# Where the squares of a LayerNorm are summed, and the order of VectorE's steps in the last stage of a fused post-LN block

**Trace summary.** How to read it: one execution, slowest core, us unless ns; L and a number is a source line. 1 busy time by engine, 2 the same in 40 slices (tenths; PEclk the granted TensorE clock), 3 DMA queues, 4 the chain that set the end, 5 groups by cost and what they waited for, 6 DMA issues and landing times.

```text
span 303.8 us, 5068 instructions
## 1 busy us (share of the span) xinstructions
PE 289.7 (95%) x1907; PEld 254.7 (84%) x1907; DVE 197.4 (65%) x352; ACT 184.7 (61%) x245; POOL 112.8 (37%) x178
## 2 busy tenths in 40 slices
PE   8999898999999999999999999999999999999980
PEld 4788766666769999999999999999998887888880
DVE  2679988997868977898776786504135445344362
ACT  1966558988998967976986979251144452312210
POOL 4000003343344988898788600000033333322321
PEclk9999999999999999999999999999999999999995
DMA  6999999999999301111110111119237785443222
GB/s 225 398 355 356 378 383 288 252 262 224 206 190 199 89 19 37 35 37 35 37 41 32 52 55 35 54 36 245 103 131 257 239 272 203 169 167 140 105 120 97
DMA packets 28480, 49.77 MB, mean 164 GB/s; under 512 B 2464, under 2 KB 11936, under 8 KB 28448
## 3 DMA queue, kind: packets, MB, share of 16 engines
q1 hardware_dynamic: 23392, 40.53, 39.1%
q0 software_dynamic: 4352, 8.39, 15.4%
q10 hardware_dynamic: 704, 0.46, 0.5%
HBM read 36.79 MB, written 12.58 MB: 163 GB/s over the span
## 4 chain that ended last, share of the span: by engine, by line
PE 80%; SPq 7%; DVE 4%; DMA 3%; ACT 2%; issue 2%; POOL 0%; DVEq 0%; ACTq 0%
PE acc L560 20%; PE acc L562 20%; PE acc L561 20%; PE acc L543 5%; PE acc L489 4%; DMA w<-in_w2d 3%; PE acc L464 2%; SPq L275 2%; PE acc L499 2%; PE acc L465 2%; PE acc L466 2%; SPq L279 1%; SPq L274 1%; PE acc L431 1%; PE acc L476 1%
## 5 line engine op out<-in xcount | busy, mean ns | idle before, releaser
L560 PE MATMUL acc<-lin,zz 128*128 128x256 f32 (+2 forms) x424 | 130.2, 307 | 0.3 <-issue 0.3
L562 PE MATMUL acc<-lin,zz 128*128 128x256 f32 (+2 forms) x424 | 129.8, 306 | 0.0
L561 PE MATMUL acc<-lin,zz 128*128 128x256 f32 (+2 forms) x424 | 129.6, 306 | 0.0
L560 PEld LDWEIGHTS acc<-lin,zz 128*128 128x128 f32 x424 | 80.0, 189 | 4.6 <-issue 0.5
L561 PEld LDWEIGHTS acc<-lin,zz 128*128 128x128 f32 x424 | 80.2, 189 | 4.0
L562 PEld LDWEIGHTS acc<-lin,zz 128*128 128x128 f32 x424 | 80.1, 189 | 4.1
L725 ACT ACTIVATE leaf<-planes,lut,flip 128x1024 f32<-128x1024 uint8 x56 | 67.4, 1238 | 1.3 <-DVE dest L999 1.3
L999 DVE COPY_PREDICATED leaf<-planes,leaf 128x1024 f32<-128x1024 uint8 x32 | 43.6, 1362 | 12.6 <-ACT leaf L725 11.8
L1394 POOL DMA_DIRECT2D z<-in_xr x16 | 19.5, 1220 | 70.9 <-ACT z L707 69.4
L828 ACT ACTIVATE junk<-rows,cols 128x1024 bf16<-128x1024 f32 x15 | 17.2, 1150 | 39.6 <-POOL cols L1368 39.6
L1366 POOL TENSOR_TENSOR cols<-cols 128x1 f32<-128x1 f32 x15 | 9.0, 603 | 74.6 <-DVE rows L1119 74.6
(11 more groups left out here) (110 smaller groups left out, 438.3 us busy)
## 6 DMA issues: line engine op xcount, KB each, us to landing
z<-in_xt SPq DMA_DIRECT2D x16, 512.0 KB, 9.4
z<-in_xr POOLq DMA_DIRECT2D x16, 512.0 KB, 8.7
out_rows<-rows SPq DMA_DIRECT2D x15, 512.0 KB, 2.9
out_rows<-parts SPq DMA_DIRECT2D x32, 128.0 KB, 1.7
rows<-out_rows SPq DMA_DIRECT2D x16, 256.0 KB, 2.7
w<-in_w1d SPq DMA_DIRECT2D x7, 512.0 KB, 9.2
off_band<-in_mask_rest SPq DMA_DIRECT2D x8, 448.0 KB, 4.4
w<-in_w2d SPq DMA_DIRECT2D x3, 584.0 KB, 9.0
```

Of the source, the lines that this page charges most:

```text
L560: nc.tensor.matmul(bank, hi, w_hi, start=k == 0, stop=False)
L561: nc.tensor.matmul(bank, hi, w_lo, start=False, stop=False)
L562: last = nc.tensor.matmul(bank, lo, w_hi, start=False, stop=k == KB - 1)
```

**Old kernel.**

| | before |
|---|---|
| median of 3 runs | 306.03 us |
| profiled execution: time, span | 305.57 us, 303.8 us |
| TensorE busy (share of the span) | 289.7 us (95%) |
| VectorE busy | 197.4 us (65%) |
| ScalarE busy | 184.7 us (61%) |
| GpSimd busy | 112.8 us (37%) |
| TensorE's share of the chain of waits that ended last | 80% |
| mean granted TensorE clock | 0.989 |

**Computes.**

```python
attn = jnp.einsum('ds,td->st', w1, w2) * sparse_mask
y = jax.nn.gelu(jnp.einsum('bds,st->bdt', x, attn) + b2, approximate=False)
x = _layernorm(x + y)                        # first LayerNorm
e = jnp.linalg.norm(x, axis=-1)
y_l = jnp.einsum('bsi,oi->bso', x, dequant(qweight, lut4, 4))
y_h = jnp.einsum('bsi,oi->bso', x, dequant(qweight, lut8, 8))
y = jnp.where((e > 64)[..., None], y_h, y_l) + bias
x = _layernorm(x + y)                        # second LayerNorm
```

**Patch.** Only group 0 (tiles 0 to 3) keeps its Gram matrices. For groups 1 to 3, in the last stage, VectorE puts high and low part of z together again (`make_whole`, 128x1024 at a time), ScalarE squares that in place, VectorE adds the four squared pairs and folds the two halves (`add_squares`, `fold_squares`), and TensorE sums over the partitions with four matmuls against a column of ones (`group_squares`). VectorE copies the four columns (`read_sums`) and GpSimd works out rstd for the group. Group 1 is worked on between the sweeps and the last stage, group 2 beside tiles 2 to 6, group 3 beside tiles 7 to 10; their column sums stand behind the matmuls of tiles 1, 7 and 11. The test for tokens of norm over 64 is done by group and not once. VectorE's order in the last stage becomes first half's bias, second half's bias, normalise tile j - 1, where the second and third were exchanged before. The steps of the decoding are dealt out anew over the two sweeps: 28 in the first and 37 in the second, where it was 32 and 33.

```diff
     STATS_AHEAD = 2
+    GRAM_TILES = PER_GROUP
+    SQUARE_BANK = {1: 5, 2: 6, 3: 7}
+    SQUARES_BEHIND = {1: 1, 7: 2, 11: 3}
+    STATISTICS_BEHIND = {2: 1, 7: 2, 11: 3}
+    HIGH_BEHIND = {4: 0, 5: 1, 9: 2, 12: 3}
+    SUM_STEPS = {2: ((2, 0),), 3: ((2, 1),), 4: ((2, 2), (2, 3)), 5: ((2, 4), (2, 5)), 6: ((2, 6), (2, 7)),
+                 7: ((3, 0), (3, 1)), 8: ((3, 2), (3, 3)), 9: ((3, 4), (3, 5)), 10: ((3, 6), (3, 7))}
     LAST_PAIR = KB - 2
     LAST = TILES - 1
-    FLAG_BEHIND = LAST - 4
+    FLAG_BEHIND = LAST - 2
     LATE = (LAST_PAIR, LAST_PAIR + 1)
...
     FIRST_Z = [((1, 0), (1, 1)), ((1, 2),), ((1, 3),)] + [((2 + n // PAIRS, n % PAIRS),) for n in range(2 * PAIRS)] + [()] * 5
-    FIRST_STEPS = [2, 2, 2, 1, 2, 2, 2, 1, 2, 2, 2, 2, 3, 2, 3, 2]
-    SECOND_STEPS = [2] * 15 + [3]
+    FIRST_STEPS = [2, 2, 2, 1, 1, 2, 1, 2, 1, 2, 2, 2, 2, 2, 2, 2]
+    SECOND_STEPS = [3, 2, 2, 3, 2, 2, 2, 3, 2, 2, 2, 3, 2, 2, 2, 3]
     BESIDE = (0, 2, 1, 3, 5, 4, 6)
...
         parts = at("parts", 160.25, [8, WIDE], f32)
+        whole = [at(f"whole{n}", kib, [2, GROUP], f32) for n, kib in enumerate((160.25, 196.3125, 164.28125))]
+        square_sum = at("square_sum", 194.3125, [GROUP], f32)
         leaf = at("leaf", 168.3125, [4, D], f32)
...
         eye = eye2[:, P:2 * P]
+        WHOLE_STEPS, WHOLE_IN = (0, 1, 2, 4), (0, 1, 2, 1)
         UNIT_BANKS, GRAM_BANKS, SUM_BANK = (4, 5, 6, 7, 0, 1, 2, 3), (4, 5), 7
...
         gram_done, squares_read = sem("gram_done"), sem("squares_read")
-        var1, rstd1 = sem("var1"), sem("rstd1")
+        mean1, var1, rstd1 = sem("mean1"), sem("var1"), sem("rstd1")
+        whole_made, squared1, squares_added = (sem(n) for n in ("whole_made", "squared1", "squares_added"))
         mean2, squared2, var2_made, rstd2_made = (sem(n) for n in ("mean2", "sq2", "var2m", "rstd2m"))
...
                 elif b == KB - 1:
-                    pe.wait_ge(squares_read, TILES)
+                    pe.wait_ge(squares_read, GRAM_TILES)
                 elif b > 1:
...
+            def group_squares(g):
+                pe.wait_ge(squares_added, PAIRS * g)
+                for c in range(PER_GROUP):
+                    last = nc.tensor.matmul(acc[:, SQUARE_BANK[g], c:c + 1], square_sum[:, c * P:(c + 1) * P], one_col,
+                                            start=True, stop=True)
+                last.then_inc(gram_done, 1)
+
             for j in range(STATS_AHEAD):
...
             for j in range(TILES):
-                if STATS_AHEAD <= j + 1 < TILES:
+                if STATS_AHEAD <= j + 1 < GRAM_TILES:
                     tile_squares(j + 1)
...
                     linear_part(j, 2, 2).then_inc(tile_done, 1)
+                if j in SQUARES_BEHIND:
+                    group_squares(SQUARES_BEHIND[j])
             pe.wait_ge(bad_made, 1)
...
                     if m < TILES + 8:
-                        act.wait_ge(var1, 4 * (m - 8) + 1)
+                        act.wait_ge(mean1, m - 7)
                 width = QUARTER if q else WIDE
...
                                      accum_out=off_sum[:, b:b + 1]).then_inc(off_summed, 1)
+
+            def square_whole(g, r):
+                n = PAIRS * (g - 1) + r
+                act.wait_ge(whole_made, n + 1)
+                part = whole[WHOLE_IN[r]][:, :, :]
+                nc.scalar.activation(part, part, ACT.Square).then_inc(squared1, 1)
...
             make_lin_hi(LAST_PAIR)
+            square_whole(1, 0)
+            square_whole(1, 1)
             make_lin_hi(LAST_PAIR + 1)
+            square_whole(1, 2)
+            square_whole(1, 3)
             for j in range(LAST):
...
                 square2(j)
+                for g, n in SUM_STEPS.get(j, ()):
+                    if n in WHOLE_STEPS:
+                        square_whole(g, WHOLE_STEPS.index(n))
             act.wait_ge(last_centred, 1)
...
                 if h == 0:
-                    dve.wait_ge(rstd1, j + 1)
+                    dve.wait_ge(rstd1, j // PER_GROUP + 1)
                     if j == 0:
...
                 nc.vector.reduce_sum(off_total, off_sum, AXIS.X).then_inc(flag_step, 1)
-                dve.wait_ge(high_made, 1)
+                dve.wait_ge(high_made, GROUPS)
                 nc.vector.reduce_max(any_high, high, AXIS.X).then_inc(flag_step, 1)
...
+            def make_whole(g, r):
+                if (g, r) == (1, 0):
+                    for slot in range(4):
+                        dve.wait_ge(spilled[slot], 16 * (EARLY_PARTS // 8))
+                if (g, r) == (1, 2):
+                    for slot in range(4, 8):
+                        dve.wait_ge(spilled[slot], 16 * (EARLY_PARTS // 8))
+                if r == 0 and g > 1:
+                    dve.wait_ge(squares_added, PAIRS * (g - 1))
+                elif r == 3:
+                    dve.wait_ge(squares_added, PAIRS * (g - 1) + 1)
+                pair = slice(2 * r, 2 * r + 2)
+                nc.vector.tensor_tensor(whole[WHOLE_IN[r]][:, :, :], zz[:, 0, g, pair, :].bitcast(f32),
+                                        zz[:, 1, g, pair, :].bitcast(f32), ALU.add).then_inc(whole_made, 1)
+
+            def add_squares(g, r):
+                dve.wait_ge(squared1, PAIRS * (g - 1) + r + 1)
+                if r > 1:
+                    dve.wait_ge(squares_added, PAIRS * (g - 1) + r - 1)
+                total = whole[0][:, :, :]
+                nc.vector.tensor_tensor(total, total, whole[WHOLE_IN[r]][:, :, :], ALU.add).then_inc(squares_added, 1)
+
+            def fold_squares(g):
+                dve.wait_ge(squares_added, PAIRS * g - 1)
+                if g > 1:
+                    dve.wait_ge(gram_done, GRAM_TILES + g - 1)
+                nc.vector.tensor_tensor(square_sum[:, :], whole[0][:, 0, :], whole[0][:, 1, :], ALU.add).then_inc(
+                    squares_added, 1)
+
+            def sum_step(g, n):
+                if n in WHOLE_STEPS:
+                    make_whole(g, WHOLE_STEPS.index(n))
+                elif n == 7:
+                    fold_squares(g)
+                else:
+                    add_squares(g, (3, 5, 6).index(n) + 1)
+
+            def read_sums(g):
+                dve.wait_ge(gram_done, GRAM_TILES + g)
+                nc.vector.tensor_copy(zsq[:, PER_GROUP * g:PER_GROUP * (g + 1)],
+                                      acc[:, SQUARE_BANK[g], 0:PER_GROUP]).then_inc(squares_read, 1)
+
             for j in range(STATS_AHEAD):
...
             for j in range(TILES):
-                if STATS_AHEAD <= j + 1 < TILES:
+                if STATS_AHEAD <= j + 1 < GRAM_TILES:
                     tile_squares(j + 1)
...
                 done = decode_steps(SECOND_STEPS[j], done)
+            sum_step(1, 0)
+            sum_step(1, 1)
             make_lin_lo(LAST_PAIR)
+            sum_step(1, 2)
+            sum_step(1, 3)
             make_lin_lo(LAST_PAIR + 1)
+            for n in range(4, 8):
+                sum_step(1, n)
...
                 add_bias(j, 0)
+                add_bias(j, 1)
                 if j:
                     normalise2(j - 1)
-                add_bias(j, 1)
+                for g, n in SUM_STEPS.get(j, ()):
+                    sum_step(g, n)
+                if j in STATISTICS_BEHIND:
+                    read_sums(STATISTICS_BEHIND[j])
                 if j == FLAG_BEHIND:
...
-            def tile_statistics1(j):
-                c = slice(j, j + 1)
-                pool.wait_ge(squares_read, j + 1)
+            def tile_mean1(j):
                 pool.wait_ge(saved, j + 1)
-                statistics1(c, parts[:, j % 8, QUARTER:QUARTER + 1], var1, 4 * j)
+                nc.gpsimd.tensor_scalar(mean[:, j:j + 1], parts[:, j % 8, QUARTER:QUARTER + 1], 1.0 / D, None,
+                                        ALU.mult).then_inc(mean1, 1)
+
+            def group_statistics1(g):
+                c = slice(PER_GROUP * g, PER_GROUP * (g + 1))
+                if g == 0:
+                    pool.wait_ge(squares_read, GRAM_TILES)
+                    pool.wait_ge(mean1, TILES)
+                else:
+                    pool.wait_ge(squares_read, GRAM_TILES + g)
+                nc.gpsimd.tensor_tensor(mean_sq[:, c], mean[:, c], mean[:, c], ALU.mult).then_inc(var1, 1)
+                nc.gpsimd.tensor_scalar(var[:, c], zsq[:, c], 1.0 / D, None, ALU.mult).then_inc(var1, 1)
+                pool.wait_ge(var1, 4 * g + 2)
+                nc.gpsimd.tensor_tensor(var[:, c], var[:, c], mean_sq[:, c], ALU.subtract).then_inc(var1, 1)
+                pool.wait_ge(var1, 4 * g + 3)
+                nc.gpsimd.tensor_scalar(mean_sq[:, c], var[:, c], EPS, None, ALU.add).then_inc(var1, 1)
+                pool.wait_ge(var1, 4 * g + 4)
                 nc.gpsimd.tensor_tensor(rstd[:, c], mean_sq[:, c], neg_halves[:, c], ALU.pow).then_inc(rstd1, 1)
...
             for j in range(TILES):
-                tile_statistics1(j)
-            pool.wait_ge(rstd1, TILES)
-            find_high(slice(0, TILES), norm_step, 0, high_made)
```

(12 more changed lines are left out.)

**After the run.** New time over old: 0.9781, so faster.

| | before | after |
|---|---|---|
| median | 306.01 us | 298.95 us (298.25 to 300.53, 4 runs) |
| ratio, 95% interval | | 0.9781 [0.9765, 0.9798] |
| profiled execution: time, span | 305.57 us, 303.8 us | 298.25 us, 296.4 us |
| TensorE busy | 289.7 us (95%) | 281.9 us (95%) |
| VectorE, ScalarE busy | 197.4, 184.7 us | 217.9, 195.7 us |

What follows compares the result with a forecast made beforehand. TensorE was taken to bound the kernel in both sweeps and the last stage. From 306.0 us, less 11.4 for Gram matrices, plus 2 for column sums, 1 for sweep waits and 2 for last-stage waits: 299.6 us, range 295 to 304.

Steps and rivals of the forecast that it cites:

- TensorE's time in twelve Gram matrices: In the sweeps: twelve Gram matrices of 0.95 us leave TensorE, 11.4 us off the path that sets the end.
- The column sums: On TensorE: the twelve column sums that replace the Gram matrices cost 2 us, by estimate.
- Waits in the sweeps: In the sweeps: ScalarE's decoding between saves may make a turn late here and there, 1 us lost.
- Waits behind tiles 7 and 11: Last stage: VectorE late with squares of groups 2 and 3; TensorE waits up to 2.5 us each, 2 us taken for both.
- the one foreseen: Last stage: GpSimd's 0.60 us operations in a row, five for statistics, six for the test, each delaying VectorE's rstd.
- The step that failed: Last stage: new order of bias and normalising frees banks TensorE did not wait for; worth nothing, or costs some tenths.
- VectorE's load: Last stage: 2.4 us a tile plus two passes of 1.22 us make 4.8, against TensorE's about 5.5; fits, but barely.
- strongest way to the other side: Last stage: VectorE, ScalarE, GpSimd fall behind for good; TensorE waits over 4 us behind both tiles and for banks; 309 us.

**Why the prediction was right, and where it was not.**

**The main cause is TensorE's time in twelve Gram matrices.** The prediction said that TensorE bounds the kernel in both sweeps and that twelve times 0.95 us, 11.4 us, would leave the path that sets the end. The two traces show 10.96 us less up to the last turn. With the twelve matrices put back on TensorE alone, unread, the kernel took 309.36 us, 10.4 us more than the changed kernel. That is the time of the kernel before, 305.9 us, and the 3 to 4 us of the replacement, so the reads of diagonals and the statistics that left VectorE and GpSimd gave nothing that shows.

**The column sums** were put at 2 us by estimate and measure 2.5 us: 0.81 to 0.92 us for each of three groups. The trace has 24 matmuls at their line for 12 in the program, and a group of them holds TensorE for almost as long as a Gram matrix of eight matmuls with 256 columns (0.95 us).

**Waits in the sweeps** were put at 1 us; they came to 0.4 us at most, the 11.4 us less what was found; the profile shows TensorE waiting for 0.2 us of it, at one turn. That the decoding's steps were dealt out anew had no part in it: with the old dealing the kernel took 298.61 us.

**Waits behind tiles 7 and 11** were put at 2 us for both. Behind tile 7 it was 0.8 us, behind tile 11 none. The path was the one foreseen, GpSimd's operations in a row ahead of the rstd that VectorE waits for. But they were not of one size: the five of a group's statistics took 2.5 us (217.48 to 220.02) and the six of a test 4.7 us (225.78 to 230.50), where 0.60 us each makes 3.0 and 3.6. From 225.78 to 238.86 us GpSimd had no pause in the changed kernel. With the squares and their sums left out altogether the kernel took 296.0 us, so the whole of the replacement costs 3.0 us by the times, and 3.9 us by the spans, where the prediction had 4 us without the waits in the sweeps. The sum, 299.6 us, was 0.65 us above the median: the waits were put 1.8 us too high and the column sums 0.5 us too low, which in part cancels.

**The step that failed is the one on the order.** The prediction said that the new order of bias and normalising "is worth nothing, or costs some tenths at the end". Taken alone, in the kernel before, that holds: 305.62 against 305.91 us. In the changed kernel it does not hold. With the old order put back there, and nothing else, the kernel took 309.4 us: without this part the change would have been a loss of 3.5 us. The reason is a loop. In the old order VectorE waits for the rstd of tile j - 1 before it adds the second bias of tile j, and that bias is what starts the mean, the squares and the rstd of tile j. So one tile's time is at least that chain and two operations of VectorE. It was 4.72 us in the kernel before, under TensorE's 5.6. With the passes over the squares it was 7.74 us at the tiles with the test for large norms. In a run with the old order and the test made once, behind tile 12, it was 6.06 us, and the kernel took 306.03 us. Of the 1.34 us between 4.72 and 6.06, 1.33 us are two operations of GpSimd that took longer beside VectorE's passes. What the test by groups costs in the new order was not tried. In the new order the second bias of a tile comes ahead of the wait, so the chain of one tile overlaps the work on the next. VectorE in the changed kernel around the same place, from the second bias of tile 6 to that of tile 7:

```profile
235.13 0.74 DVE L1152 SCALAR_TENSOR_TENSOR rows<-acc,cols,bias_bc 128x512 f32<-128x512 f32 x1
...
237.95 0.81 DVE L1157 TENSOR_SCALAR rows<-rows,cols 128x1024 f32<-128x1024 f32 x1 [2.08 <-POOL cols L1474]
...
241.21 0.75 DVE L1152 SCALAR_TENSOR_TENSOR rows<-acc,cols,bias_bc 128x512 f32<-128x512 f32 x1
```

Two second biases lie 6.08 us apart (235.13 and 241.21) although GpSimd is slow here too, and the wait for rstd is 2.1 us. At this pace VectorE loses 0.5 us a tile to TensorE's 5.6, where the old order lost 2.1 us at the tiles with the test, so TensorE saw less than 1 us of it behind tile 7. The prediction had counted VectorE's load (4.8 us a tile) and not the loop's latency. As its sum has no term for the order, it would have given the same time for the kernel with the old order, which took 309.4 us; that the forecast of 299.6 us came out is luck in this respect. Its strongest way to the other side, three engines that fall behind for good, with over 4 us of waiting behind both tiles and more for the banks, gives 309 us and so nearly the time of the old order. But what was seen there is another thing: 7.7 us behind tile 7, 0.35 us behind tile 11, none for banks, and a lower clock behind the long wait.

**What the loop's wait cost, beyond its length.** With the old order TensorE waited 7.7 us behind tile 7, where it waited 0.6 us in the changed kernel. That is 7.1 of the 10.4 us. The rest is the clock. TensorE in that run, the sums behind the wait and the next three matmuls:

```profile
248.35 1.87 PE L605 MATMUL acc<-cols,square_sum 128*128 128x1 f32 x8 [7.74 <-DVE square_sum L1200]
250.07 0.77 PE L571 MATMUL acc<-lin,zz 128*128 128x512 f32 x1
250.65 0.63 PE L572 MATMUL acc<-lin,zz 128*128 128x512 f32 x1
251.07 0.63 PE L573 MATMUL acc<-lin,zz 128*128 128x512 f32 x1
```

And the stretches around it (PEclk is the granted clock in parts of full speed):

```profile
240.00:244.00 4.00, 0.61 (x3) 0.17 (x1) 1.64 (x3) 2.91 (x4) 3.58 (x7) 1.00 0.65 199
244.00:248.00 4.00, 0.00 (x0) 0.00 (x0) 3.02 (x5) 0.21 (x2) 2.15 (x5) 0.58 0.38 129
...
250.00:252.00 2.00, 2.00 (x6) 1.61 (x7) 1.39 (x2) 1.04 (x2) 0.56 (x1) 0.50 0.30 112
...
256.00:260.00 4.00, 4.00 (x18) 3.21 (x18) 2.64 (x6) 1.61 (x2) 2.24 (x4) 1.00 0.09 36
```

TensorE stood still from 240.6 to 248.35 us, and the granted clock, 1.00 up to 244, is 0.50 at 250 and 1.00 again at 256. That is 1.2 instead of 2.4 GHz. At that level the sums took 1.72 us (248.35 to 250.07) and not 0.92, and one matmul came each 0.43 us and not each 0.234. Over the eleven matmuls up to 255 us that makes about 3 us with the sums, and 7.1 + 3 makes 10.1 of the 10.4 us between the two kernels. In the changed kernel the wait of under 1 us left the clock at 1.00:

```profile
240.00:242.00 2.00, 1.36 (x11) 1.27 (x11) 2.00 (x6) 0.14 (x2) 1.41 (x2) 1.00 1.00 306
```

The Trainium skill, "TensorE: Matmul & The Clock Gate", section "What's actually happening", describes these two levels and a gate that opens with activity; the rows agree.

**What to carry to other kernels.**

Work that is taken off a saturated engine and given to engines with free time cost here little more than what stays on the saturated one: 2.5 us of column sums and 0.8 us of waiting, for 11 us gained. It held only while no loop between the other engines was longer than that engine's step for more than a few tiles. So compare two numbers with that step: the load of each engine per tile, and the latency of the loop from one tile's result back to the same operation for the next. A reordering that is worth nothing alone (0.3 us here) may be what makes room for another change (10.4 us here), and the two should be judged together.

**What the hardware showed that was not expected.**

GpSimd's small operations take longer beside VectorE's operations with two operands in SBUF. VectorE and GpSimd in the changed kernel with the old order of bias and normalising put back:

```profile
238.61 1.22 DVE L1186 TENSOR_TENSOR whole<-zz 128x1024 f32<-128x1024 f32 x1
239.75 1.22 DVE L1194 TENSOR_TENSOR whole<-whole,whole 128x1024 f32<-128x1024 f32 x1
...
238.77 1.11 POOL L1465 TENSOR_TENSOR cols<-cols 128x1 f32<-128x1 f32 x1 [1.60 <-DVE rows L1152]
239.97 1.09 POOL L1467 TENSOR_SCALAR cols<-cols 128x1 f32<-128x1 f32 x1
241.03 0.66 POOL L1477 TENSOR_TENSOR cols<-cols 128x4 f32<-128x4 f32 x1
241.77 0.20 POOL L1479 TENSOR_TENSOR cols<-cols 128x4 f32<-128x4 f32 x1
```

And in the changed kernel:

```profile
232.18 1.22 DVE L1186 TENSOR_TENSOR whole<-zz 128x1024 f32<-128x1024 f32 x1
233.32 1.22 DVE L1194 TENSOR_TENSOR whole<-whole,whole 128x1024 f32<-128x1024 f32 x1
...
232.33 1.13 POOL L1477 TENSOR_TENSOR cols<-cols 128x4 f32<-128x4 f32 x1
233.54 1.06 POOL L1479 TENSOR_TENSOR cols<-cols 128x4 f32<-128x4 f32 x1
...
237.88 0.19 POOL L1465 TENSOR_TENSOR cols<-cols 128x1 f32<-128x1 f32 x1
```

In the first, the mean of tile 5 (L1465, L1467) falls together with VectorE's passes at 238.61 and 239.75 us and takes 1.11 and 1.09 us, where it was 0.63 and 0.22 us in the kernel before. The first two operations of the test (L1477, L1479) come after the passes and take 0.66 and 0.20 us. In the changed kernel it is the other way round: the same two operations fall together with passes of VectorE and take 1.13 and 1.06 us. The operation of L1465 that takes 1.11 us beside a pass takes 0.19 us at 237.88, next to a normalisation, which has one large operand. Its 0.63 us in the kernel before stand beside a first half's bias of 0.75 us, which reads two operands in SBUF. And where it is long, it ends just behind VectorE's operation: at 239.88 and 241.06 us, where the passes make way for the next operation at 239.75 and 240.88. VectorE's passes kept to 1.22 us in all of these. No run takes the passes away and leaves all else, so this is read from the rows and not shown by a run of its own. The Trainium skill, "SBUF — State Buffer", section "SBUF: two separate sides", names one port pair that VectorE and GpSimd share, held by one instruction to its end, and counts a VectorE operation with two inputs in SBUF among those that take it, against a GpSimd operation that reads SBUF, as all of these do. The rows agree as far as GpSimd's side goes.
